# A fused tokenizer and transformer layer: the score stage's steps in another order

**Profile.** How to read it: one execution, slowest core, us unless ns; L and a number is a source line. 1 busy time by engine, 2 the same in 40 slices (tenths; PEclk the granted TensorE clock), 3 DMA queues, 4 the chain that set the end, 5 groups by cost and what they waited for, 6 DMA issues and landing times.

```text
span 1022.5 us, 17258 instructions
## 1 busy us (share of the span) xinstructions
PE 814.7 (80%) x6962; PEld 657.5 (64%) x6962; DVE 648.0 (63%) x1464; ACT 668.4 (65%) x753; POOL 349.9 (34%) x256
## 2 busy tenths in 40 slices
PE   4979552666378988898899888888988898787797
PEld 3844221555266966786678677766966786586696
DVE  0565643463576687678767777776687677665552
ACT  0212120499996799689778977896799688767210
POOL 3032331256165037205620642265037204700100
PEclk9989765777579999999999999999999998998989
DMA  9730001101001000200100010001000000100000
GB/s 298 280 107 0 1 10 34 62 1 31 1 2 36 28 1 28 63 1 4 56 32 1 28 32 32 2 28 38 26 2 27 32 1 2 46 13 1 28 1 26
DMA packets 23309, 36.84 MB, mean 36 GB/s; under 512 B 1424, under 2 KB 20496, under 8 KB 23104
## 3 DMA queue, kind: packets, MB, share of 16 engines
q1 hardware_dynamic: 21344, 29.40, 8.5%
q0 software_dynamic: 1888, 6.36, 2.0%
HBM read 30.05 MB, written 10.75 MB: 40 GB/s over the span
## 4 chain that ended last, share of the span: by engine, by line
ACT 31%; PE 27%; DVE 17%; issue 4%; POOL 2%; DVEq 1%; DMA 0%; SPq 0%; ACTq 0%
PE ps L1335 11%; ACT scores L990 7%; ACT scores L993 5%; PE ps L1299 5%; DVE key_mass L1149 5%; ACT scores L944 4%; ACT ln_one_plus_cos L943 4%; ACT scores L974 3%; PE ps L1348 3%; PE ps L1390 2%; ACT scores L977 2%; POOL scores L887 2%; DVE stats L1063 2%; ACT L1022 2%; PE ps L1284 1%
## 5 line engine op out<-in xcount | busy, mean ns | idle before, releaser
L887 POOL TENSOR_TENSOR scores<-ln_one_plus_cos,scores 82x1312 f32<-82x1312 f32 x64 | 190.6, 2989 | 58.3 <-ACT scores L944 58.3
L1348 PE MATMUL ps<-w_down,hidden 128*128 128x256 f32 x576 | 148.4, 412 | 22.8 <-DVE h L1140 22.5
L880 POOL TENSOR_TENSOR v_weighted<-v_weighted 82x256 f32<-82x256 f32 x64 | 39.1, 611 | 330.8 <-DVE v_weighted L1152 330.8
L1348 PEld LDWEIGHTS ps<-w_down,hidden 128*128 128x128 f32 x576 | 114.8, 206 | 44.8 <-DVE h L1140 25.0
L1115 DVE TENSOR_SCALAR scores<-ps 82x656 f32<-82x656 f32 x128 | 104.8, 828 | 28.1 <-PE ps L1270 28.1
L1149 DVE TENSOR_REDUCE key_mass<-scores 82x16 f32<-82x1312 f32 x64 | 95.3, 1489 | 21.4 <-ACT scores L993 21.4
L1335 PE MATMUL ps<-x2T,w_gate_up 128*128 128x328 f32 x384 | 93.3, 324 | 7.2 <-DVE sigmoid L1131 4.0
L1335 PE MATMUL ps<-x2T_lo,w_gate_up 128*128 128x328 f32 x384 | 90.7, 318 | 5.8 <-DVE x2T_lo L1093 5.8
L1335 PE MATMUL ps<-x2T,w_gate_up_lo 128*128 128x328 f32 x384 | 90.3, 316 | 0.0
L984 ACT ACTIVATE sigmoid<-ps 128x328 f32<-128x328 f32 x96 | 42.1, 439 | 72.3 <-PE ps L1335 72.0
L1131 DVE TENSOR_TENSOR sigmoid<-ps,sigmoid 128x328 f32<-128x328 f32 x96 | 47.1, 491 | 65.8 <-ACT sigmoid L984 65.8
(11 more groups left out here) (189 smaller groups left out, 1689.0 us busy)
## 6 DMA issues: line engine op xcount, KB each, us to landing
h_in<-tokens SPq DMA_DIRECT2D x8, 640.0 KB, 4.4
h_bias<-tokens SPq DMA_DIRECT2D x8, 640.0 KB, 4.4
out<-h SPq DMA_DIRECT2D x8, 640.0 KB, 3.3
tokens<-in_txt SPq DMA_DIRECT2D x1, 4928.0 KB, 36.7
patches<-in_patches SPq DMA_DIRECT2D x1, 2304.0 KB, 23.7
patches<-in_patches SPq DMA_DIRECT2D x1, 1536.0 KB, 17.0
h_in<-tokens SPq DMA_DIRECT2D x8, 128.0 KB, 4.3
h_bias<-tokens SPq DMA_DIRECT2D x8, 128.0 KB, 4.3
```

The costliest lines, as they stand in the source:

```text
L887: pool.tensor_tensor(sc[0:S, s, :], lnp[0:S, s % 2, :], sc[0:S, s, :], ALU.subtract).then_inc(x_ready, 1)
L1348: last = pe.matmul(bank(b, C), hid[:, k, ROWS[t]:ROWS[t] + P], w.d[:, k, :], start=(k == 0), stop=(k == HK - 1))
```

**Timings so far.**

| | before |
|---|---|
| median of 3 runs | 1025.32 us (1024.32 to 1031.98) |
| profiled execution | 1024.9 us, span 1022.5 us |
| PE, busy | 814.7 us (80%) |
| ACT, busy | 668.4 us (65%) |
| DVE, busy | 648.0 us (63%) |
| POOL, busy | 349.9 us (34%) |
| chain that ended last | ACT 31%, PE 27%, DVE 17%, issue 4%, POOL 2% |

**Reference program.**

```python
def _L0_attn_ref(x, w_qkv, b_qkv, w_out, b_out):
    ...
    q, k, v = jnp.split(qkv, 3, axis=-1)
    to_heads = lambda t: t.reshape(B, S, NUM_HEADS, HEAD_DIM).transpose(0, 2, 1, 3)
    q = _l2norm(to_heads(q))
    k = _l2norm(to_heads(k))
    v = to_heads(v)
    cos = jnp.einsum('bhsd,bhtd->bhst', q, k)
    g_dist = jnp.arccos(jnp.clip(cos, -1.0 + EPS, 1.0 - EPS)) * SPHERE_RADIUS
    attn_score = (1.0 + g_dist / BANDWIDTH ** 0.5) ** (-D_INTRINSIC - ALPHA)
    n_r = jnp.sum(attn_score, axis=-1)
    n_c = jnp.sum(attn_score, axis=-2)
    k_tilde = (n_r ** (-A))[..., :, None] * attn_score * (n_c ** (-A))[..., None, :]
    probs = k_tilde / jnp.maximum(jnp.sum(k_tilde, axis=-1, keepdims=True), 1e-12)
    out = jnp.einsum('bhst,bhtd->bhsd', probs, v)
    ...
    return out @ w_out.T + b_out
...
h = _L0_tok_ref(x, ...)
h = jnp.concatenate([h, txt], axis=1)
h = h + _L0_attn_ref(_layernorm(h, axis=-1), L0_attn_w_qkv, L0_attn_b_qkv, L0_attn_w_out, L0_attn_b_out)
h = h + _L0_ffn_ref(_layernorm(h, axis=-1), L0_ffn_w_gate, L0_ffn_w_up, L0_ffn_w_down)
```

**Change tried.** The list of ScalarE's steps is drawn up anew. In the score half it takes the logarithms of samples 0 to 3 only; pair 0's ln follows the third turning, and pair 0's exp and the logarithms of samples 4 to 7 follow the last. Pair 3's ln and exp go from the end of the MLP half into slot 3. The second turnings (`turn_o`, `out_turned`) handle two samples at once, with 4 buffers of `o`. `clip` works on a whole sample. The down sums (`result`) stand ahead of the key masses on VectorE, whose slots are 0, 2 and 4. The first moments are in slot 3 and the normalise in slot 5; there VectorE waits for GpSimd's bias add, and GpSimd's next subtraction for the normalise. The values of samples 0 to 7 are made in slots 5, 6 and 7.

```diff
-        STEPS_AT = [[], [("logs", 0)], [("logs", 1)],
-                    [("logs", 2), ("set", SIG_ATAN), ("tanh", 0)],
-                    [("atan", 0), ("set", LN_EXP), ("logs", 3)],
-                    [("ln", 0), ("logs", 4)], [("exp", 0), ("logs", 5)], [("logs", 6)]]
+        STEPS_AT = [[], [("logs", 0)], [("logs", 1)], [],
+                    [("set", SIG_ATAN), ("tanh", 0)], [("atan", 0), ("set", LN_EXP)], [("logs", 2)], [("logs", 3)]]
+        LAST_STEPS = [("ln", 0), ("exp", 0)] + [("logs", n) for n in range(4, G)]
...
-        POWERS = [(1, "ln"), (1, "exp"), (2, "ln"), (3, "ln"), (2, "exp"), (3, "exp")]
-        MASS_AT = {0: 1, 1: 2, 3: 3}
+        POWERS = [(1, "ln"), (1, "exp"), (2, "ln"), (2, "exp")]
+        POWERS_AT = {3: 3}
+        MASS_AT = {0: 1, 2: 2, 4: 3}
+        DIFFERENCES_AT = {2: 0, 3: 1, 6: 2, 7: 3}
         RSTD2_AT = 2
...
         LAST_AT = 3
-        V_AT = {4: 0, 5: 1, 6: 2, 7: 3}
+        TURNED_AT = {3: 0, 5: 1, 7: 2, G + 1: 3}
+        V_AT = {5: (0,), 6: (1,), 7: (2, 3)}
         DOWN_AT = {-1: (0,), 0: (1,), 1: (2,), 2: (3,), 3: (4,), 4: (5,)}
...
                 JOBS.append(("out", s - 1, 0, o_ready, G, s - 1))
-            if s > 1:
-                JOBS.append(("oT", s - 2, 0, oT_ready, G, s - 2))
+            if s in TURNED_AT:
+                JOBS.append(("oT", TURNED_AT[s], 0, oT_ready, HV, TURNED_AT[s]))
             JOBS += [("down", t, -1, y_ready, NR, t) for t in DOWN_AT.get(s, ())]
-            if s in V_AT:
-                JOBS.append(("v", V_AT[s], 1, v_ready, 4, V_AT[s]))
+            JOBS += [("v", k, 1, v_ready, 4, k) for k in V_AT.get(s, ())]
         JOBS += [("x1T", n, 2, x1T_ready, 3, n) for n in range(3)]
...
                         add_bias(it)
-                    if 1 in now and s:
-                        difference(it + 1, s - 1)
+                    if 2 in now and s == 5:
+                        pool.wait_ge(x1_ready, (it + 3) * NR)
+                    if 1 in now and s in DIFFERENCES_AT:
+                        difference(it + 1, DIFFERENCES_AT[s])
                 if 1 in now:
-                    difference(it + 1, G - 1)
+                    for s in range(4, G):
+                        difference(it + 1, s)
                 for u in range(4 if 2 in now else 0):
...
-            def out_turned(it, s):
-
-                act.wait_ge(o_tr, it * G + s + 1)
-                act.activation(oT[:, :, s * S:(s + 1) * S],
-                               bank(4 + NUMBER["oT", s] % 4, CK * S).rearrange("p (c n) -> p c n", c=CK), ACT.Copy
+            def out_turned(it, k):
+
+                act.wait_ge(o_tr, it * HV + k + 1)
+                act.activation(oT[:, :, 2 * k * S:2 * (k + 1) * S],
+                               bank(4 + NUMBER["oT", k] % 4, 2 * CK * S).rearrange("p (c n) -> p c n", c=CK), ACT.Copy
                                ).then_inc(oT_ready, 1)
...
+            def steps(it, wanted):
+                for step, n in wanted:
+                    if step == "logs":
+                        logs(it + 1, n)
+                    elif step == "set":
+                        act.preload_act_table_set(n)
+                    elif step in ("tanh", "atan"):
+                        angle(it + 1, n, step)
+                    else:
+                        power(it + 1, n, step)
+
             def body(it, before, now):
...
                 for s in range(G):
+                    if 0 in now and s - 1 in TURNED_AT:
+                        out_turned(it, TURNED_AT[s - 1])
                     if 0 in now and s not in OUT_ON_DVE:
                         weighted_out(it, s)
-                    if s == 2 and 2 in now:
+                    if s == 4 and 2 in now:
                         rstd(rstd1, mv1, mv1_ready, it + 2, rstd1_ready, rstd_order(it, 1))
-                    for step, n in STEPS_AT[s] if 1 in now else ():
-                        if step == "logs":
-                            logs(it + 1, n)
-                        elif step == "set":
-                            act.preload_act_table_set(n)
-                        elif step in ("tanh", "atan"):
-                            angle(it + 1, n, step)
-                        else:
-                            power(it + 1, n, step)
-                    if 0 in now and s > 1:
-                        out_turned(it, s - 2)
+                    if 0 in now and s in POWERS_AT:
+                        power(it, POWERS_AT[s], "ln")
+                        power(it, POWERS_AT[s], "exp")
+                    if 1 in now:
+                        steps(it, STEPS_AT[s])
+                if 0 in now:
+                    out_turned(it, 2)
                 if 1 in now:
-                    logs(it + 1, G - 1)
+                    steps(it, LAST_STEPS[0:1])
                 if 0 in now:
-                    out_turned(it, G - 2)
-                    out_turned(it, G - 1)
+                    out_turned(it, 3)
+                if 1 in now:
+                    steps(it, LAST_STEPS[1:])
+                if 0 in now:
                     if 2 not in now:
...
-            def clip(g, s, q):
-                dve.wait_ge(s_done, g * 2 * G + 2 * s + q + 1)
-                dve.tensor_scalar(sc[0:S, s, 4 * PAIR * q:4 * PAIR * (q + 1)].rearrange("p (b n) -> p b n", b=2),
-                                  ps[0:S, 2 * q:2 * q + 2, 0:2 * PAIR], -1.0 + COS_EPS, 1.0 - COS_EPS,
-                                  ALU.max, ALU.min).then_inc(clip_ready, 1)
+            def clip(g, s):
+                dve.wait_ge(s_done, g * 2 * G + 2 * s + 2)
+                dve.tensor_scalar(sc[0:S, s, :].rearrange("p (b n) -> p b n", b=4),
+                                  ps[0:S, 0:4, 0:2 * PAIR], -1.0 + COS_EPS, 1.0 - COS_EPS,
+                                  ALU.max, ALU.min).then_inc(clip_ready, 2)
...
                 dve.wait_ge(orec_ready, it * G + s + 1)
-                if s >= 2:
-                    dve.wait_ge(o_tr, it * G + s - 1)
-                dve.tensor_tensor(o[0:S, s % 2, :].rearrange("p (h d) -> p h d", d=HD), pv[:, :, 0:HD],
+                if s >= 4:
+                    dve.wait_ge(o_tr, it * HV + s // 2 - 1)
+                dve.tensor_tensor(o[0:S, s % 4, :].rearrange("p (h d) -> p h d", d=HD), pv[:, :, 0:HD],
                                   osum[0:S, s % 2, :].unsqueeze(2).to_broadcast([S, NH, HD]), ALU.mult
...
                     if score:
-                        clip(it + 1, s, 0)
+                        clip(it + 1, s)
                     if out_ and s:
                         head_out(it, s - 1)
-                    if score:
-                        clip(it + 1, s, 1)
+                    for t in DOWN_AT.get(s, ()) if down else ():
+                        result(it - 1, t)
                     if out_ and s in MASS_AT:
                         key_mass(it, MASS_AT[s])
-                    for t in DOWN_AT.get(s, ()) if down else ():
-                        result(it - 1, t)
-                    if score and s in V_AT:
-                        values(it + 1, V_AT[s])
-                    if proj and out_ and s == 1:
+                    for k in V_AT.get(s, ()) if score else ():
+                        values(it + 1, k)
+                    if proj and out_ and s == 3:
                         moments1(it + 2)
-                    if proj and s == 6:
+                    if proj and s == 5:
+                        if out_:
+                            dve.wait_ge(hb_ready, it + 1)
                         normalise(x1, h_in, mv1, rstd1, mv1_ready, rstd1_ready, it + 2, x1_ready)
...
-            def turn_o(it, s, before, now):
-                b = claim(pe, it, before, now, "oT", s)
-                pe.wait_ge(o_ready, it * G + s + 1)
+            def turn_o(it, k, before, now):
+
+                b = claim(pe, it, before, now, "oT", k)
+                pe.wait_ge(o_ready, it * G + 2 * k + 2)
                 for c in range(CK):
-                    last = pe.transpose(bank(b, S, P, c * S), o[0:S, s % 2, c * P:(c + 1) * P],
-                                        w.ident[0:S, 0:S])
+                    for i in range(2):
+                        last = pe.transpose(bank(b, S, P, (2 * c + i) * S), o[0:S, (2 * k + i) % 4, c * P:(c + 1) * P],
+                                            w.ident[0:S, 0:S])
                 last.then_inc(o_tr, 1)
...
             def project(it, t, now):
-                pe.wait_ge(oT_ready, it * G + -(-(ROWS[t] + P) // S))
+                pe.wait_ge(oT_ready, it * HV + -(-(ROWS[t] + P) // (2 * S)))
                 if t >= 4:
...
                         turn_back(it, s - 1, before, now)
-                        if s > 1:
-                            turn_o(it, s - 2, before, now)
+                        if s in TURNED_AT:
+                            turn_o(it, TURNED_AT[s], before, now)
                     for t in DOWN_AT.get(s, ()) if -1 in now else ():
                         down(it, t, before, now)
```

(9 more changed lines are left out.)

**Outcome.** Run time went up by 2.0%.

The changed kernel takes 1046.37 us (median of 4 runs, 1045.64 to 1048.53) against 1024.82 us before (1021.01 to 1031.98); the ratio is 1.0205, 95% interval 1.0147 to 1.0263. It is slower by about 21 us.

A forecast was written before the change was run, and what follows sets the result against it. ScalarE was taken to rule the score half (busy 34.34 of 35.90 us). About 6.3 - 3.8 = 2.5 us more a trip, 15 us in six, plus the ends, made 17 us more: 1042 us, range 1008 to 1060.

The forecast's parts named there:

- the tail: ScalarE from last turning to first query square: 13.1 us against 6.77, so 6.3 us later relative to the turning.
- the sample loop: Score half up to the last turning: at most some 6 us to squeeze out, projections expected 3 to 4 us earlier.
- the two obstacles named: In the score half: first down sum delays pair 1's key mass about 1 us; normalise waits some 1 us for bias add.
- the query part behind the tail: From first query square to the next trip's first table load; the prediction gave it no change of its own.
- the ends: Outside the six full trips: first and seventh score stages may add about 5 us, last stage gains 2 to 3.
- The other side: Sample loop packs almost without idle time, gains 8 us or more; trip 2 us shorter, near 1010 us; faster by over 1%: 0.25.

**Why the prediction was right, and where it was too low.**

**The cause.** The change moved pair 0's exponential and four logarithm pairs on ScalarE behind the last turning of the attention output, and the queries and keys of a later group wait for ScalarE behind them. That stretch, the tail, grew from 6.77 us to 13.18 us, 6.41 us a trip, while the sample loop ahead of it gave back only 4.6 us (51.7 to 47.1). The prediction said just this: a tail of 13.1 us, 6.3 us more, and 3.8 us gained. Two runs bear it out. With the exponential alone moved ahead of the turning, into a wait of 3.48 us that the change had opened there, the tail was 2.3 us shorter and the kernel went from 1046.37 to 1032.62 us. With one logarithm pair moved as well, and all else of the change kept, the tail was 8.2 us and the kernel took 1013.23 us, 0.987 of the kernel before (0.981 to 0.993).

**The loop.** The argument was that VectorE and TensorE were busy for 29.57 and 29.31 of 35.90 us there, so that taking ScalarE's work away could give at most some 6 us, and following the order by hand gave 3 to 4. It gave 4.6. Of the two obstacles named, the down sum that stands ahead of pair 1's key mass on VectorE waits 1.17 us, and the normalise waits 1.32 us for GpSimd's bias add (about 1 us was said of each). With that wait and GpSimd's wait for the normalise left out, the kernel was 20.5 us slower (1066.91 us). GpSimd's work then ran beside the normalise and stretched it from 2.03 to 5.77 us in most trips: the waits are protection.

**The step that was missing: the query part behind the tail.** The prediction let everything behind the first query square take as long as before. It took 11.2 to 13.0 us in place of 10.84. In a typical trip TensorE waits 4.55 us for ScalarE there, and the granted clock of the following 13 us is 0.74, where it was 1.00 before: eight matmuls of the head sums take 1.32 us in place of 0.76, because part of the stretch runs at 1.2 and not 2.4 GHz. Over the six trips the granted clock was 0.66 to 0.85, the lowest in the longest part and the highest in the shortest. With matmuls put into both of TensorE's waits, whose results nobody reads, the clock stayed at 1.00 and the part took 10.7 us in every full trip, with the tail as long as ever. The page "TensorE: Matmul & The Clock Gate" of the Trainium skill (section "Why this matters for your kernels") advises to leave no long idle gaps between bursts of matmuls; the trace agrees for the wait of 4.55 us. But filling the long wait alone was not enough: behind a remaining wait of 1.38 us the head sums took 1.32 us again, and only 2.6 us of the kernel came back.

**The sum.** Predicted were 2.5 us a trip from tail and loop, 15 us in six trips, and about 2 us at the ends: 1042 us. Measured were 1.9 us a trip from tail and loop (6.41 less 4.55, the mean of the six), 1.6 us a trip from the clock, 20.6 us in six trips, and 0.5 us at the ends: 1046.37 us. That the total is only 4 us off is in part luck: a loop gain sized some 0.8 us too small hid half of the missing clock term. At the ends, about 5 us more at the first score stage and the seventh trip and 2 to 3 us less at the last had been put down; the start, seventh and eighth trips took 4.1 us more together (1.6, -1.7 and 4.1), and the end 3.6 us less.

**The other side.** The prediction's strongest way to a faster kernel was a loop that packs almost without idle time and gains 8 us, with the turning by pairs and the single clip helping. Nothing of the kind was seen: with ScalarE's list and the place of the normalise put back as before, and those parts kept, the kernel took 1025.68 us, 0.9984 of the one before (0.9946 to 1.0023). A faster kernel was to be had, but by a shorter tail, not by a loop that gains 8 us.

**What to carry to other kernels.**

When work is moved behind a hand-over to fill an engine's idle time there, count what goes in against what the idle time holds: here 6.77 us were free and 13.18 us were put in, and the 6.41 us too many were paid in every trip, while the move gained only 4.6 us of loop. The best order tried put in 8.2 us. Look then for the wait that has opened on the other side of the hand-over (3.48 us here), since the first steps of the tail may fit into it: 2.4 us of them did, and the loop did not get longer by them. And if the engine made to wait is TensorE, look behind the wait for a lower granted clock and count its slower matmuls too.

**What the runs showed of the hardware.**

- VectorE's normalise (six fp32 tensor_scalar instructions, 128x256, from and to SBUF) takes 2.03 us with GpSimd idle, and 3.1 to 7.8 us where it stands largely beside GpSimd's tensor_tensor. With the two waits between them left out, the shortest, median and longest of its single instructions took 399, 403 and 3161 ns: most are not touched, and one stands for about as long as one of GpSimd's instructions (2.99 us for a subtraction, 3.48 us for the bias add). GpSimd's two subtractions took 5.95 us and 6.17 us beside it, against 5.97 us alone. VectorE's clips (1.51 us beside a subtraction, 1.52 us with GpSimd idle) and pairs of value adds (0.74 and 0.75 us) show no such stretch. The page "GPSIMD Engine Reference" of the Trainium skill (section "Key points") has the two engines share their SBUF interfaces, with contention where a VectorE instruction is in a two-port mode or has two SBUF inputs; the direction agrees, which mode these instructions ran in no run here shows.
- TensorE's granted clock fell not only behind a wait of 4.55 us but also where waits of 0.69 and 1.38 us stood with three pairs of matmuls between them, and behind 2.27 and 1.35 us. It held where both were filled, and it held behind single waits of 0.92 to 1.19 us in the kernel with the tail of 8.2 us (head sums 0.76 us). Behind the same wait of 4.55 us it was 0.66 to 0.85 over the query part of one kernel's six trips; what sets the difference no run here shows.
